# Order sums of the first latitude block sent straight to the SBUF partitions that the transform reads

## What was changed

A tile `z_first` of 128 x 2048 floats in SBUF takes the place of `z_tok` and `w_tok1` (it holds both as its halves). Stores of block 1 go from staging straight into it: each of 8 stores per pair of steps now gathers 8 staging partitions into one partition (8 KB). `load_z` does nothing for units 0 and 1; the transform waits for the stores. Block 2 still goes through DRAM, with `z` laid out so that its stores and loads move longer runs (1 KB and 4 KB, where they moved 512 B and 1 KB). The first table of block 2 is held until the stores of block 1 have landed, where it was held until unit 0 had been read back. For the new layout the scaled input is written by pairs of sequences, with twice as many VectorE instructions over the same elements.

```diff
 class Legendre:
     def store(self, eng, pair):
         eng.wait_ge(self.copied, pair + 1)
         half, n = divmod(pair, H_PAIRS)
         for g in range(GROUPS):
-            src = self.stage[pair % S_RING][g * GROUP:g * GROUP + R, :].rearrange("r (s k) -> r s k", s=2 * SLOTS)
-            at = (n * GROUPS + g) * 2 * SLOTS
-            dst = self.z[half, at:at + 2 * SLOTS].rearrange("s r k -> r s k")
-            eng.dma_start(dst, src).then_inc(self.stored[pair % S_RING], 16)
+            at = sl(2 * GROUPS * n + 2 * g, 2)
+            rows = self.stage[pair % S_RING][g * GROUP:g * GROUP + R, :].rearrange("r (x k) -> r x k", x=2)
+            if half:
+                eng.dma_start(self.z[at].rearrange("x r k -> r x k"), rows).then_inc(self.stored[pair % S_RING], 16)
+            else:
+                for x in range(2):
+                    eng.dma_start(self.z_first[at.start + x:at.start + x + 1, :], rows[:, x]).then_inc(self.stored[pair % S_RING], 16)
...
-    z = nc.dram_tensor("z", [BLOCKS, ORDERS - 1, R, P], F32, kind="Internal").ap()
+    z = nc.dram_tensor("z", [P, R, 2 * P], F32, kind="Internal").ap()
...
+            z_first = sb("z_first", [P, PAIRS * TT * D])
+            z_tiles = [z_first[:, sl(u * TT * D, TT * D)].rearrange("p (t x) -> p t x", t=TT) for u in range(PAIRS)]
...
     def sync_program(sp):
         for s in range(L_STEPS):
             if s == H_STEPS:
-                sp.wait_ge(z_loaded[0], 32)
+                lg.wait_stored(sp, H_PAIRS)
             lg.load(sp, s)
...
         def dft(i, u):
-            pe.wait_ge(z_loaded[pair_of(u)], 32 * (block_of(u) + 1))
+            if block_of(u):
+                pe.wait_ge(z_loaded[pair_of(u)], 16)
+            else:
+                lg.wait_stored(pe, H_PAIRS)
             bank_free(pe, job, u)
+            orders = z_in(u).rearrange("p (c n e k) -> p c n e k", c=2, n=TT, e=2)
             for e in range(2):
-                for c in range(2 * e, 2 * e + 2):
-                    mm = nc.tensor.matmul(bank(job, u)[:, sl(e * T, T)], z_in(u)[:, c, sl(i * P, P)],
-                                          dft_sb[:, c, :], start=(c == 2 * e), stop=(c == 2 * e + 1))
+                for c in range(2):
+                    mm = nc.tensor.matmul(bank(job, u)[:, sl(e * T, T)], orders[:, c, i, e, :],
+                                          dft_sb[:, 2 * e + c, :], start=(c == 0), stop=(c == 1))
...
         def load_z(u):
-            if block_of(u):
-                job_filled(act, "norm", u - 1)
-                legendre_over(act)
-            else:
-                lg.wait_stored(act, H_PAIRS)
-            view = z[block_of(u)].rearrange("(x e) (c n) k -> e x c n k", e=2, c=2)[:, :, :, sl(TT * pair_of(u), TT)]
-            for e in range(2):
-                act.dma_start(z_in(u)[:, 2 * e:2 * e + 2, :], view[e].rearrange("x c n k -> x c (n k)")).then_inc(z_loaded[pair_of(u)], 16)
+            if not block_of(u):
+                return
+            job_filled(act, "norm", u - 1)
+            legendre_over(act)
+            at = sl(pair_of(u) * R // PAIRS, R // PAIRS)
+            act.dma_start(z_in(u), z[:, at, :].rearrange("x r k -> x (r k)")).then_inc(z_loaded[pair_of(u)], 16)
...
     def vector_program(dve):
         for lo, hi in zip(X_CUTS, X_CUTS[1:]):
             for j in range(J):
-                nc.vector.tensor_tensor(
-                    lg.xs[:, j, lo:hi, :].rearrange("p m (c n) -> p m c n", c=2), xv[:, lo:hi],
-                    eig[:, j, lo:hi].unsqueeze(2).unsqueeze(3).to_broadcast([P, hi - lo, 2, SEQS]),
-                    ALU.mult).then_inc(x_scaled, 1)
+                for u in range(PAIRS):
+                    ins = nc.vector.tensor_tensor(
+                        lg.xs[:, j, lo:hi, sl(4 * u, 4)].rearrange("p m (c n) -> p m c n", c=2), xv[:, lo:hi, :, sl(TT * u, TT)],
+                        eig[:, j, lo:hi].unsqueeze(2).unsqueeze(3).to_broadcast([P, hi - lo, 2, TT]), ALU.mult)
+                ins.then_inc(x_scaled, 1)
```

## The computation

```python
coeff = complex(xi[..., 0], xi[..., 1]) * sqrt_eig            # 32 x 256 (l) x 257 (orders m)
x = einsum('nlm,mlk->nkm', coeff, pct)                        # Legendre sums, one table per order
h = irfft(x, n=512, axis=-1, norm='forward')                  # 32 sequences x 256 tokens x 512
h = h + gated_delta_net(layernorm(h))                         # q,k,v,g,o projections, conv of 4 taps, recurrence
h = h + bitlinear_down(silu(bitlinear(y)) * bitlinear(y))     # y = layernorm(h), ternary weights, width 1408
```

## The kernel as it stood

| | |
|---|---|
| Time, median of 3 (lowest, highest) | 579.82 us (579.59, 579.87) |
| Profiled execution: its time, span of its slowest core | 582.36 us, 580.6 us |
| Spans of the 8 cores | 569.8 to 580.6 us |
| TensorE matmul busy | 470.2 us (81%) |
| VectorE, ScalarE, GpSimd busy | 334.6, 295.4, 232.8 us |
| SyncE/ScalarE queue traffic: q1 and q10 | 74.73 MB and 2.36 MB |
| HBM read, written | 86.78 MB, 4.19 MB |
| Chain that ended last, largest parts | PE 51%, DMA 23% (table<-in_table 20%, z_tok<-z 2%) |

### One profiled run, no edit

The page is one execution under the profiler, slowest core; times in us unless marked ns, Lnnn a source line. Parts: engine busy times, 40 slices in busy tenths (PEclk is TensorE's granted clock), DMA queues, the critical chain, the costliest instruction groups (busy, mean ns, idle before and its releaser), DMA issues.

```text
span 580.6 us, 12484 instructions; the slowest of 8 cores (569.8 to 580.6 us)
## 1 busy us (share of the span) xinstructions
PE 470.2 (81%) x4788; PEld 355.7 (61%) x4788; DVE 334.6 (58%) x847; ACT 295.4 (51%) x821; POOL 232.8 (40%) x310
## 2 busy tenths in 40 slices
PE   0446565564169698999898999999999999999996
PEld 0334344443158586987577976688776777566662
DVE  0523632125165625475477988898836677478674
ACT  1034444234136533466456775376745666556673
POOL 2122441224120342005553077752255565366664
PEclk9999955556589989999899999999999999999999
DMA  8999999998599989878620002100000000100100
GB/s 249 321 319 319 330 337 327 330 332 286 154 321 305 344 287 321 293 233 310 232 78 1 2 19 73 38 1 1 2 2 1 36 2 1 38 2 0 38 2 37
DMA packets 23547, 91.78 MB, mean 158 GB/s; under 512 B 3840, under 2 KB 10368, under 8 KB 15168
## 3 DMA queue, kind: packets, MB, share of 16 engines
q1 hardware_dynamic: 16432, 74.73, 38.7%
q0 software_dynamic: 4240, 13.90, 7.4%
q10 hardware_dynamic: 2816, 2.36, 1.5%
HBM read 86.78 MB, written 4.19 MB: 157 GB/s over the span
## 4 chain that ended last, share of the span: by engine, by line
PE 51%; DMA 23%; DVE 11%; ACT 5%; issue 5%; POOL 4%; SPq 1%; ACTq 0%; DVEq 0%; POOLq 0%
DMA table<-in_table 20%; PE bank L526 11%; PE bank L720 10%; PE bank L234 9%; PE bank L734 6%; PE bank L627 2%; DMA z_tok<-z 2%; DVE ch_k L1144 2%; PE bank L549 2%; DVE acc_u L1240 1%; PE bank L559 1%; PE bank L672 1%; POOL acc_u L1338 1%; PE bank L660 1%; DVE ch_v L1144 1%
## 5 line engine op out<-in xcount | busy, mean ns | idle before, releaser
L234 PE MATMUL bank<-table,x_scaled 128*32 128x128 f32 x2048 | 96.8, 347 | 60.5 <-DMA table<-in_table 38.3
L234 PEld LDWEIGHTS bank<-table,x_scaled 128*32 128x32 f32 x2048 | 74.5, 138 | 77.0 <-issue 75.6
L1349 POOL DMA_DIRECT2D w_raw<-in_w_all x49 | 27.4, 560 | 153.0 <-DVE w_below L1027 101.0
L1338 POOL TENSOR_TENSOR acc_g<-acc_g 128x256 f32<-128x256 f32 x44 | 37.2, 845 | 62.8 <-DVE acc_g L1240 62.5
L720 PE MATMUL bank<-yt_hi,w_ternary 128*128 128x256 f16 x264 | 59.6, 273 | 0.9 <-DVE ch_v L1144 0.8
L720 PE MATMUL bank<-yt_lo,w_ternary 128*128 128x256 f16 x264 | 59.6, 272 | 0.0
L242 ACT ACTIVATE z_stage<-bank 128x512 f32<-128x512 f32 x32 | 19.1, 596 | 76.4 <-PE bank L234 76.4
L1240 DVE SCALAR_TENSOR_TENSOR acc_g<-bank,w_scale,acc_g 128x256 f32<-128x256 f32 x88 | 38.4, 478 | 32.1 <-ACT acc_g L943 32.1
L526 PE MATMUL bank<-xt_hi,wa_hi 128*128 128x256 f16 x192 | 52.4, 273 | 0.0
L526 PE MATMUL bank<-xt_hi,wa_lo 128*128 128x256 f16 x192 | 52.3, 273 | 0.0
L526 PE MATMUL bank<-xt_lo,wa_hi 128*128 128x256 f16 x192 | 52.3, 273 | 0.0
(11 more groups left out here) (210 smaller groups left out, 1157.1 us busy)
## 6 DMA issues: line engine op xcount, KB each, us to landing
table<-in_table SPq DMA_DIRECT2D x64, 1024.0 KB, 9.5
w_raw<-in_w_all POOLq DMA_DIRECT2D x53, 256.0 KB, 7.7
x_in<-in_x SPq DMA_DIRECT2D x1, 2056.0 KB, 12.4
out<-h SPq DMA_DIRECT2D x8, 256.0 KB, 2.1
z<-z_stage SPq DMA_DIRECT2D x112, 16.0 KB
z_tok<-z ACTq DMA_DIRECT2D x6, 256.0 KB, 3.8
dft_sb<-in_dft SPq DMA_DIRECT2D x1, 512.0 KB, 20.7
w_tok<-z ACTq DMA_DIRECT2D x2, 256.0 KB, 9.5
```

Of the source, the lines that this page charges most:

```text
L234: mm = self.nc.tensor.matmul(out, flat[:, j, m * R:m * R + GROUP], table[:, i, j, :], start=(j == 0 and m > 0), stop=(j == J - 1), tile_po ...
L1338: nc.gpsimd.tensor_tensor(first, first, second, ALU.add).then_inc(sems[f"{kind}_sum"], 1)
L1349: pool.dma_start(raw_of(kind, i), w_all[A_PIECES + i if kind == "m" else i]).then_inc(raw_loaded[n % RAW_RING], 16)
```

## Forecast, written ahead of the run

Table loads (DMA) were taken to bound the kernel up to 270 us, TensorE from about 300 us. From 579.8 us, 6.0 for the earlier table and transform and 0.3 for smaller terms gave about 573.5 us, range 568.5 to 578 us.

## Timing with the edit

Run time went up by 0.84%.

The changed kernel took 584.54 us (median of 14, lowest 581.85) against 579.81 us (median of 14) for the kernel before: a ratio of 1.0084, 95% interval 1.0062 to 1.0106. It is slower by 0.8%, where 1.1% faster was forecast.

A forecast was written before the change was run, and what follows sets the result against it.

The forecast's parts named there:

- Taking out the read back lets the table and the transform start 6 us earlier: Between the blocks: the first table of block 2 goes 7.3 us earlier, less some 1.3 us for added stores, so 6 us.
- The 10.86 us read as those of the first table: Between the blocks: the time the first table of block 2 was said to take to come after its issue at 157.35 us.
- The last pair's eight stores cost 1.3 us more: End of block 1: eight stores where four took 1.34 us to issue, so some 1.3 us of the gain come back.
- two smaller terms: Less HBM traffic (up to 1 us gained) and SyncE's added store issue in block 1, together put at 0.3 us of gain.
- the 2 MB fewer across HBM: Less HBM traffic, including unit 1's half megabyte read while tables were waited for; claimed worth up to 1 us.
- SyncE's eight stores are mostly hidden behind the two tables in flight: Block 1, between table loads: added store issue can delay one load in two by up to 1.7 us, mostly hidden.
- The prediction's own rival: Block 1 loads latency bound: 1.7 us in each of 14 pairs, a third (8 us) showing, about 582 us; slower given 0.10.
- The shift reaches the end nearly whole: After the first transform: later work hangs on table and transform, then TensorE bounds, so the 6 us reach the end nearly whole.

## Afterwards

### Why the prediction was wrong

**The main cause.** In block 1, SyncE needs 5.4 us to issue the eight direct stores of a pair of steps, where four stores to DRAM took it about 1.8 us (medians over the cores), and it issues the next tables only behind them. The last staging copy of block 1 therefore starts at 147.8 us in place of 143.6 (mean of the cores). With four such stores in place of eight, half of the data left out, the kernel took 0.9901 of the time before (0.9878 to 0.9925); with all eight but an eighth of the bytes it stayed slow, 1.0053 (1.0021 to 1.0085). So the number of issues is the cause, not what they move. The DMA engines say the same: from 25 to 138 us they are busy 0.99 to 1.00 of the time before, 0.93 to 0.96 in the change and 0.98 to 1.00 with half of the stores.

**"Taking out the read back lets the table and the transform start 6 us earlier": right only with cheap stores.** The chain had 7.3 us between the landing of the stores and the issue of the first table of block 2. With four stores to DRAM and no read back (units 0 and 1 computed from a tile filled once with input data), the first transform started 6.4 us earlier (148.4 against 154.8 us) and the kernel took 0.9905 of the time before (0.9879 to 0.9930), 5 to 5.5 us less. In the change the first transform starts at 155.2 us: nothing of it is left. The 10.86 us read as those of the first table belong to the second, issued 0.4 us behind it; TensorE uses the first from 165.45 us. The sum does not need this figure.

**"The last pair's eight stores cost 1.3 us more": mis-sized by three.** ScalarE took 5.24 us for them, where four took 1.34. The term assumed the old cost of one issue, about 0.33 us, and doubled only the number; the new form costs 0.63 us each. The gap from last copy to first transform is 7.4 us, against 4.9 with four cheap stores to DRAM. The landing made up for a little of it: from the end of the last issue to the first transform it is 1.5 us, where it is 2.7 us with the stores to DRAM (and also with direct stores that SyncE issued). Of the two smaller terms, the 2 MB fewer across HBM came (86.78 to 85.73 MB read, 4.19 to 3.15 MB written); what they gave was not measured by itself.

**"SyncE's eight stores are mostly hidden behind the two tables in flight": the step that failed.** It was sized at 1.7 us more for a pair, at most; it is 3.6 us more, and it is not hidden. Five and a half microseconds of issue, some 7 us for a table to land, 2 us of sums and 0.6 us of copy close a loop of 15.5 us or more for two pairs, and the whole of block 1 before ran at 15.8 us for two ((143.6 - 25.1) / 15 pairs = 7.9 us each). The new loop was no longer hidden by the transfers but as long as they are, so every delay shows: 8.2 us for a pair. At 2.7 us of issue for a pair (half of the stores), more than before too, it stays hidden. The prediction's own rival (the added issue time counts in every pair, a third of it shows, about 582 us) had the right mechanism and too small a chance. That its time comes near the measured 584.5 us is partly luck: it put 8 us on block 1, where 4.2 us were lost; the rest came from the last stores and from the term below.

**A term that was missing.** ScalarE issues the stores of the last two pairs, and meanwhile converts no weight pieces, so GpSimd asks for the next ones late, along with the new tables. On the slowest core one piece took 9.57 us to land, and ScalarE's part of the second transform stood behind it. The normalised tokens of unit 0 come 13.5 us after the first transform in place of 10.1. With these stores issued by SyncE they come after 10.2 us; with the tables held back for the pieces, after 10.0 us. Neither made the kernel faster: the first kept the ratio of 1.0084 (1.0060 to 1.0108), as its last stores then landed later, and the second took 1.0116 (1.0050 to 1.0181), as the tables, which the first transposes also wait for, came later.

**"The shift reaches the end nearly whole": right in direction, rough in size.** In the profiled executions, against the kernel before, the first transposes moved by +3.6, -4.8 and -8.2 us (the change; four stores to DRAM and no read back; half of the stores), and the mean span of the cores by +3.6, -4.7 and -8.5 us. In the other four kernels the spans moved by less: +5.9 and +5.4 us (eight stores and a read back), +5.9 and +4.2 (tables held back), +3.5 and +1.6 (an eighth of the bytes), +1.2 and -1.4 (SyncE issues the last stores). The profiled execution of the change is also its longest: over 13 executions its cores have a mean span of 576.8 us, 1.5 us above the 575.3 of the kernel before in its one profiled execution.

**What the slowest core adds.** The time is that of the slowest core, and with eight stores the cores lie further apart. With an eighth of the bytes, over 10 executions, the mean span of the cores is 576.9 us and that of the slowest 582.6; the kernel before, over 18 executions on the same chip, has 575.5 and 579.7. So the mean loses 1.3 us and the slowest core 2.9. Why the delay falls unevenly was not tested.

**What a page says beside it.** The Trainium skill, page Perfetto Trace Analysis, section What "DMA-bound" means, lists the issuing engine's sequencer as a bottleneck of its own, seen as a track that is solid with DMA slices. The trace agrees for the stretches of stores: in the change SyncE issues for 5.90 us from 92.67 us and starts its next load at 98.61 us, and SyncE's issue is 5% of the chain where it was 1%. Over a whole pair the track is not solid: 5.4 us of stores and two load issues of 0.36 us stand in 8.2 us, and that was enough to lose. By the Trainium skill's page DMA: Bandwidth & Descriptors, section Issuing engines are not separate DMA queues, issue from several engines saves only the time of initiating, usually small beside the transfer. Here it is not small: 0.64 us for each 8 KB store, eight times over, with 1.5 us from the end of the last issue to the first use.

### What to carry to other kernels

A store that is cut finer, to spare a trip through DRAM, is paid for in the time of the queue that issues it (here 5.4 us in place of 1.8 for each pair of steps). Count issues, take the cost of one from a row of the same form or assume that it may double, and put the sum beside the time that this queue has between two loads that matter. "Hidden behind the transfers in flight" has to be worked out as a loop (issue, landing, use, release) and compared with the transfer-bound period, since a loop that is only just as long already loses (15.5 us against 15.8 here, and 4.2 us lost over block 1). An engine that both computes and issues delays its computing by the issue, and what hangs on it may be a load that another engine asks for.

### What was not expected of the hardware

- The cost of an issue depends on the form. A store from 8 partitions into one SBUF partition held the queue for 635 ns (median), with 8 KB or 1 KB alike; one from 8 partitions to DRAM with 16 KB held it for 310 to 355 ns on cores 0, 2, 4 and 6 and for 419 to 434 ns on cores 1, 3, 5 and 7, in both kernels that store block 1 so. Why the first costs 1.5 to 2 times as much, and why the odd cores are slower at the second, is open.
- With half of the direct stores block 1 ended about 3 to 4 us earlier than with DRAM stores of either layout (139.6 against 143.5 and 143.6 us, not on one chip). It moves 0.5 MB less, an estimated 1.5 us at the 330 GB/s that this stretch had before; the rest is open. The stretch ran at 334 GB/s (mean of the cores); whether writes to DRAM hinder the reads was not tried.
- The delay falls unevenly on the cores. In the profiled executions the last staging copies of block 1 start between 142.3 and 145.3 us before and between 144.0 and 150.5 us in the change. A cause was not tested.
